# Splitting the last normalisation between two engines, and a bias product in three bf16 parts

## The diff under test

GpSimd, which had nothing to do behind its last gather, normalises tiles 4 to 6 of each of the first six batches, and ScalarE tiles 0 to 3; the last batch stays as it was. The biases are broadcast into SBUF early, and VectorE lays them out in the preamble as three bf16 parts on 96 partitions, so that the bias product and the transpose of the has-edges table are bf16. Eight small bias loads inside the first slots fall away.

```diff
-        node_biases = sb("node_biases", [EB + 1, EB * D])
-        has_edges = sb("has_edges", [P, NEB, EB + 1])
+        node_biases = sb("node_biases", [3 * BP, EB * D], BF16)
+        has_edges = sb("has_edges", [P, NEB, 3, BP], BF16)
...
+            sp.dma_start(bias_b[:, 0, :], b_e.partition_broadcast(P)).then_inc(biases_loaded, 16)
+            sp.dma_start(bias_b[:, 1, :], bias.partition_broadcast(P)).then_inc(biases_loaded, 16)
             sp.dma_start(some_i, dst[0:NPT * LEAD * P]...
...
             for b in range(NEB - 1):
                 sp.wait_ge(out_ready, b + 1)
+                sp.wait_ge(pool_normed, b + 1)
...
+            for b in range(NEB - 1):
+                sc = scales[:, b % 2, :, :]
+                pool.wait_ge(norm_scalars_ready, b + 1)
+                for k in range(HALF, EB):
+                    last = nc.gpsimd.tensor_scalar(node_rows(b)[:, k, 0:D], node_rows(b)[:, k, HF:EX],
+                                                   sc[:, RSTD, k:k + 1], sc[:, NMR, k:k + 1], ALU.mult, ALU.add)
+                last.then_inc(pool_normed, 1)
...
-                nc.tensor.transpose(ps_st[1][0:EB + 1, 3 * P:4 * P], has_edges[:, b, :], ident[:, :]).then_inc(means_turned, 1)
+                nc.tensor.transpose(edges_turned, has_edges[:, b, :, :].rearrange("p s k -> p (s k)"), ident_b[:, :]).then_inc(means_turned, 1)
...
-                for k in range(EB if b < NEB - 1 else 4):
+                for k in range(HALF):
                     last = nc.scalar.activation(node_rows(b)[:, k, 0:D], node_rows(b)[:, k, HF:EX], ACT.Identity,
...
-            pre.done(nc.vector.memset(has_edges[:, :, EB:EB + 1], 1.0))
-            nc.vector.memset(node_biases[:, :], 0.0).then_inc(biases_cleared, 1)
+            pre.done(nc.vector.memset(has_edges[:, :, :, :], 0.0))
...
             pre.done(nc.vector.tensor_tensor(er_parts[:, 2, :], er_parts[:, 1, :], top(er_parts[:, 1, :]), ALU.subtract))
+
+            dve.wait_ge(biases_loaded, 32)
+            pre.done(nc.vector.memset(has_edges[:, :, :, EB:EB + 1], 1.0))
+            pre.done(nc.vector.tensor_tensor(bias_places[:, :], ident[:, 0:EB + 1], ident[:, BP:BP + EB + 1], ALU.add))
+            pre.after()
+            pre.done(nc.vector.tensor_tensor(bias_places[:, :], bias_places[:, :], ident[:, 2 * BP:2 * BP + EB + 1], ALU.add))
+            pre.after()
+            placed = [piece(n)[0:3 * BP, :] for n in (5, 6, 7)]
+            pre.done(nc.vector.tensor_tensor(placed[0]..., ALU.mult))
+            pre.after()
+            pre.done(nc.vector.scalar_tensor_tensor(out=placed[0]..., op0=ALU.mult, op1=ALU.add))
+            pre.after()
+            for n in range(2):
+                pre.done(nc.vector.tensor_tensor(placed[n + 1], placed[n], top(placed[n]), ALU.subtract))
+                pre.after()
+            for n in range(3):
+                pre.done(nc.vector.tensor_copy(node_biases[n * BP:(n + 1) * BP, :], top(placed[n])[n * BP:(n + 1) * BP, :]))
+            pre.after()
             dve.wait_ge(table_placed, 6)
...
                 if b >= 2:
                     dve.wait_ge(out_ready, b - 1)
+                    dve.wait_ge(pool_normed, b - 1)
```

More of the change, by code:

```diff
@@ L92, in gat_layer @@
     EB = 7
+    BP = 32
     NEB = NT // EB
@@ L164, in gat_layer @@
         wa = sb("wa", [P, 2, D])
-        node_biases = sb("node_biases", [EB + 1, EB * D])
-        has_edges = sb("has_edges", [P, NEB, EB + 1])
-        has_edgesT = sb("has_edgesT", [EB + 1, 2, P])
+        node_biases = sb("node_biases", [3 * BP, EB * D], BF16)
+        has_edges = sb("has_edges", [P, NEB, 3, BP], BF16)
+        has_edgesT = sb("has_edgesT", [3 * BP, 2, P], BF16)
+        bias_b = sb("bias_b", [P, 2, D])
+        bias_places = sb("bias_places", [P, EB + 1])
         inv_deg = sb("inv_deg", [P, NT, 2])
@@ L304, in gat_layer @@
         sums_added = sem("sums_added")
-        biases_cleared = sem("biases_cleared")
+        we_loaded = sem("we_loaded")
         fin_loaded = [sem(f"fin_loaded{n}") for n in range(NEB)]
@@ L321, in gat_layer @@
         tail_normed = sem("tail_normed")
+        pool_normed = sem("pool_normed")
         out_stored = sem("out_stored")
@@ L341, in gat_layer @@
         meansT = [flat_Sb[:, 0:EB * D], flat_G[:, FIRST_FREE + 2 * W2:FIRST_FREE + 2 * W2 + EB * D]]
+        edges_turned = ps_st[1][0:3 * BP, 3 * P:3 * P + P // 2].bitcast(BF16)
         fin_banks = [[ps_x, ps_f], [ps_e, ps_t], ps_main]
@@ L349, in gat_layer @@
         STD, RSTD, NMR = range(3)
+        HALF = 4
         def columns(engine, table, m, n, most, pitch=MC):
@@ L396, in _ @@
             sp.dma_start(node_table[NXC * XC * P:N, :], stage[0:TAIL, NT - 1, 0:TW]).then_inc(table_stored, 16)
-            sp.dma_start(we_sb[:, :], w_e[:, :]).then_inc(biases_loaded, 16)
+            sp.dma_start(we_sb[:, :], w_e[:, :]).then_inc(we_loaded, 16)
             sp.wait_ge(tables_ready, 1)
@@ L411, in _ @@
                 load_ef(m, m, True)
[L412 to L416, removed]
             with sp.Fori(0, (NM - RING) // RING) as i:
@@ L711, in add_edges @@
                 last.then_inc(edge_part_done, 1)
-            pe.wait_ge(biases_loaded, 16 + (EB + 1) * 16)
+            pe.wait_ge(we_loaded, 16)
             clear(fin_banks[0])
@@ L875, in turned_edges @@
                     nc.scalar.activation(meansT[b % 2][:, k * D:e * D], ps_st[n][:, 0:(e - k) * D], ACT.Copy).then_inc(turned_means_placed, 1)
-                nc.scalar.activation(has_edgesT[:, b % 2, :], ps_st[1][0:EB + 1, 3 * P:4 * P], ACT.Copy).then_inc(turned_means_placed, 1)
+                nc.scalar.activation(has_edgesT[:, b % 2, :], edges_turned, ACT.Copy).then_inc(turned_means_placed, 1)
             def root(b):
@@ L1024, in _ @@
             pre.done(nc.vector.tensor_tensor(er_parts[:, 2, :], er_parts[:, 1, :], top(er_parts[:, 1, :]), ALU.subtract))
+            dve.wait_ge(biases_loaded, 32)
[5 more added lines that the diff above has]
+            placed = [piece(n)[0:3 * BP, :] for n in (5, 6, 7)]
+            pre.done(nc.vector.tensor_tensor(placed[0].rearrange("p (k d) -> p k d", d=D),
+                                             bias_b[0:3 * BP, 0, :].unsqueeze(1).to_broadcast([3 * BP, EB, D]),
+                                             bias_places[0:3 * BP, 0:EB].unsqueeze(2).to_broadcast([3 * BP, EB, D]), ALU.mult))
+            pre.after()
+            pre.done(nc.vector.scalar_tensor_tensor(out=placed[0].rearrange("p (k d) -> p k d", d=D),
+                                                    in0=bias_b[0:3 * BP, 1, :].unsqueeze(1).to_broadcast([3 * BP, EB, D]),
+                                                    scalar=bias_places[0:3 * BP, EB:EB + 1],
+                                                    in1=placed[0].rearrange("p (k d) -> p k d", d=D), op0=ALU.mult, op1=ALU.add))
+            pre.after()
[5 more added lines that the diff above has]
+            pre.after()
             dve.wait_ge(table_placed, 6)
@@ L1206, in node_scales @@
                 ep.done(nc.vector.tensor_scalar(inv_deg[:, k:e, 1:2], cnt, 1.0, None, ALU.add))
-                ep.done(nc.vector.tensor_scalar(has_edges[:, k // EB:e // EB, 0:EB],
-                                                A[:, k:e, ONE].rearrange("p (b k) -> p b k", k=EB), 1.0, None, ALU.min))
+                ep.done(nc.vector.tensor_scalar(has_edges[:, k // EB:e // EB, :, 0:EB],
+                                                A[:, k:e, ONE].rearrange("p (b k) -> p b k", k=EB).unsqueeze(2)
+                                                .to_broadcast([P, (e - k) // EB, 3, EB]), 1.0, None, ALU.min))
                 ep.done(nc.vector.tensor_scalar(A[:, k:e, EX:ROW], A[:, k:e, EX:ROW], DEN_FLOOR, None, ALU.max))
@@ L1268, in _ @@
                 norm_scalars(b)
-            for k in range(4, EB):
+            for k in range(HALF, EB):
                 sc = scales[:, (NEB - 1) % 2, :, :]
```

## The computation

```python
hf = nfeat @ W_fc                                   # N x 128, 8 heads of 16
e = leaky_relu(el[src] + er[dst], 0.2)
ex = exp(e - segment_max(e, dst)[dst])
agg = segment_sum((ex / denom[dst])[:, :, None] * h[src], dst)
gat = agg.reshape(N, H * D) + bias
sfeat = hf / (indeg + 1.0)[:, None]
ef = efeat @ W_e + b_e
h_e = segment_sum(ef, dst) / maximum(indeg, 1.0)[:, None]
return layernorm(x + gat + sfeat + h_e)
```

## Where the time went without the edit

| what | value |
|---|---|
| time, median of 3 runs | 1098.19 us (1097.73 to 1099.85) |
| profiled execution: own time; span | 1100.4 us; 1098.6 us |
| busy: TensorE, VectorE, ScalarE, GpSimd | 811.7, 707.6, 525.3, 758.9 us |
| GpSimd's gathers (L481), count and mean | 766, 952 ns each |
| GpSimd's idle time ended by VectorE's products (L1173) | 1.5 us in 5 waits, 0.3 us the longest |
| chain that ended last, by engine | GpSimd 49%, issue 32%, TensorE 6% |
| VectorE tensor_tensor 128x896 f32 (L1217), mean | 1063 ns |
| VectorE cast 128x896 f32 (L1001) | 0.63 us |
| last bank cleared ahead of the finalisation's own products (L693) | 1048.18 us, 0.59 us |

### Its profile

How to read it: one execution, slowest core, us unless ns; L and a number is a source line. 1 busy time by engine, 2 the same in 40 slices (tenths; PEclk the granted TensorE clock), 3 DMA queues, 4 the chain that set the end, 5 groups by cost and what they waited for, 6 DMA issues and landing times.

```text
span 1098.6 us, 32436 instructions
## 1 busy us (share of the span) xinstructions
PE 811.7 (74%) x8160; PEld 676.4 (62%) x8162; DVE 707.6 (64%) x2555; ACT 525.3 (48%) x2368; POOL 758.9 (69%) x806
## 2 busy tenths in 40 slices
PE   5665867867777857877786869688688777686896
PEld 5654756656665646666665657566566656575753
DVE  4685765756755746756665757566666657575876
ACT  3753534545534534544444435444445445453377
POOL 6777777777777777777777777777777777774000
PEclk9967886967867876877777787868878788786899
DMA  8554443534444443534444444434444444443912
GB/s 206 149 137 118 106 125 94 133 96 106 123 104 122 126 102 96 129 99 109 117 112 116 105 124 101 127 94 123 104 112 117 110 119 104 122 104 87 248 37 85
DMA packets 179533, 127.73 MB, mean 116 GB/s; under 512 B 27700, under 2 KB 166754, under 8 KB 179378
## 3 DMA queue, kind: packets, MB, share of 16 engines
q1 hardware_dynamic: 150962, 69.88, 22.7%
q0 software_dynamic: 25248, 54.90, 21.6%
q10 hardware_dynamic: 3168, 1.57, 0.5%
HBM read 119.64 MB, written 6.60 MB: 115 GB/s over the span
## 4 chain that ended last, share of the span: by engine, by line
POOL 49%; issue 32%; PE 6%; ACT 4%; DVE 4%; POOLq 3%; DMA 1%; DVEq 1%; ACTq 0%; SPq 0%
POOL G L481 48%; POOLq L504 3%; PE ps_pair L609 3%; DVE rows L1173 1%; PE ps_t L586 1%; ACT acc L885 1%; ACT ST L779 1%; POOL rows L492 1%; ACT el_now L792 1%; PE ps_st L637 1%; DMA G<-node_table,srcT 0%; DMA S<-src 0%; ACT ps_x L866 0%; DVE halves L1236 0%; ACT Sb L875 0%
## 5 line engine op out<-in xcount | busy, mean ns | idle before, releaser
L481 POOL DMA_INDIRECT G<-node_table,srcT x766 | 729.2, 952 | 233.7 <-issue 230.6
L609 PE MATMUL ps_pair<-rows,S 128*128 128x265 f32 x1664 | 464.6, 446 | 0.0
L609 PEld LDWEIGHTS ps_pair<-rows,S 128*128 128x128 f32 x1664 | 372.2, 227 | 80.2
L779 ACT ACTIVATE ST<-ps_st 128x1024 bf16<-128x1024 bf16 x104 | 105.8, 1018 | 279.7 <-PE ps_st L637 269.7
L586 PE MATMUL ps_t<-nodes,ST 128*128 128x16 bf16 x2496 | 80.5, 190 | 161.1 <-issue 159.9
L792 ACT ACTIVATE el_now<-G 128x8 f32 x832 | 94.2, 201 | 187.9 <-POOLq L474 172.0
L1173 DVE TENSOR_TENSOR rows<-G,ps_e 128x128 f32<-128x128 f32 x832 | 169.3, 282 | 22.2 <-ACT ps_e L815 21.2
L586 PEld LDWEIGHTS ps_t<-nodes,ST 128*128 128x128 bf16 x2496 | 75.8, 103 | 170.8 <-issue 170.8
L1033 DVE TENSOR_TENSOR Sb<-ps_e,dlocT 128x2048 bf16<-128x2048 f32 x52 | 118.8, 2284 | 0.2 <-ACT ps_e L771 0.2
L1141 DVE TENSOR_TENSOR zz<-el_now,ps_t 128x128 f32<-128x128 f32 x52 | 14.8, 285 | 139.3 <-PE ps_t L586 109.2
L786 ACT ACTIVATE nodes<-er_parts 128x24 f32 x832 | 99.5, 232 | 0.0
(11 more groups left out here) (264 smaller groups left out, 809.0 us busy)
## 6 DMA issues: line engine op xcount, KB each, us to landing
rows<-edge_attr SPq DMA_DIRECT2D x832, 64.0 KB
G<-node_table,srcT POOLq DMA_INDIRECT x766
node_table<-acc SPq DMA_DIRECT2D x12, 272.0 KB
out<-acc SPq DMA_DIRECT2D x6, 448.0 KB
G<-x SPq DMA_DIRECT2D x4, 448.0 KB, 6.4
G<-node_table SPq DMA_DIRECT2D x4, 448.0 KB, 6.6
acc<-x ACTq DMA_DIRECT2D x6, 256.0 KB, 7.0
acc<-x SPq DMA_DIRECT2D x6, 256.0 KB, 8.6
```

The lines of the kernel that those rows point to most:

```text
L481: nc.gpsimd.indirect_dma_start(out=place, out_offset=None, in_=table, in_offset=bass.IndirectOffsetOnAxis(ap=srcT[:, t:t + 1], axis=0)).th ...
L609: nc.tensor.matmul(o, S[:, r, c, :], rows[:, r, c, 0:ROW], start=c == 0, stop=True, skip_group_check=True).then_inc(columns_summed, 1)
L779: nc.scalar.activation(ST[:, h * (MC // 2):(h + 1) * (MC // 2), :].rearrange("p c n -> p (c n)"), ps_st[h][:, :].bitcast(BF16), ACT.Copy). ...
```

## A guess before measuring

GpSimd's gathers were taken to bound the kernel to about 1004 us, then ScalarE's rounds the finalisation's batches 0 to 4. Gains 3.8 + 1.3 - 0.4 = 4.7 us gave 1093.5 us, range 1091.0 to 1096.8.

## On the chip

About level: a run takes 0.39% less time than it did.

| | before | after |
|---|---|---|
| time, median of 13 runs each | 1099.17 us (1097.73 to 1101.88) | 1094.24 us (1092.82 to 1097.29) |
| ratio to before, 95% interval | | 0.9961 (0.9952 to 0.9969), or 4.3 us less (3.4 to 5.3) |
| profiled execution: own time; span | 1100.4 us; 1098.6 us | 1094.05 us; 1092.2 us |

The forecast was 1093.5 us in a range of 1091.0 to 1096.8. The time came out within the range, but not all of the terms that add up to it did what was said.

What follows compares the result with a forecast made beforehand.

Steps and rivals of the forecast that it cites:

- The rounds: Finalisation, batches 0 to 4: three tiles less on ScalarE makes VectorE's 5.54 us round the bound; 3.8 us gained over four intervals.
- the last interval: Finalisation, batches 5 and 6: they already follow VectorE and gain nothing.
- Later batches have TensorE to spare: Finalisation after the first merge: the shorter bias product gains nothing more, since TensorE has time to spare there.
- About 1.3 us goes, once: Way to the first merge: two bf16 passes of about 0.4 us replace f32 pieces holding TensorE 1050.20 to 1051.90 us.
- The preamble: Before slot 0: about 7 us new VectorE work against 4.76 us idle; the 2 us over is absorbed by the gather-bound loop.
- the forecast had 0.4 us: Preamble: layout copies that slow a few GpSimd gathers may cost 0.4 us.
- the forecast 4.7 us: Whole kernel: total gain, 3.8 us from intervals plus 1.3 us at the first merge less 0.4 us for gathers.

## Afterwards

### Why the prediction was right, and where a step of it was not

**Main cause: two rounds were shortened together.** The change moves three of seven tiles of the normalisation from ScalarE to GpSimd and makes the bias product on TensorE a bf16 one. The finalisation turns in rounds, one per batch, on several engines at once. In the kernel before, ScalarE's was the longest, 6.51 us; TensorE's took 5.83 us when it ran freely, and VectorE's 5.45 us. Moving three tiles to GpSimd shortens the first, the bf16 bias product the second. Either alone brings nothing clear; both together bring the whole gain:

| kernel | normalisations apart, first three batches | first bank cleared to last normalisation starts | time against before |
|---|---|---|---|
| before | 6.51 us | 50.2 us | |
| GpSimd's tiles alone | 5.84 us | 50.4 us | -0.9 us (-2.6 to +0.9) |
| bias product alone | 6.53 us | 50.2 us | +0.7 us (-1.0 to +2.3) |
| both (the change) | 5.45 us | 45.8 us | -4.3 us (-5.3 to -3.4) |
| both, four tiles on GpSimd | 5.45 us | 45.4 us | -3.3 us (-4.4 to -2.2) |
| both, layout in the preamble twice | 5.45 us | 45.8 us | -2.3 us (-3.3 to -1.2) |

(The clearing of the first PSUM bank is TensorE's first work in the finalisation. The two columns of intervals are read from one trace each. In the first trace of the kernel before the row of the first bank's clearing is missing; 1043.26 us is taken, as far ahead of the second bank's at 1043.47 us as in the other traces.)

**The rounds: right in size.** The forecast was that three tiles less on ScalarE would make VectorE's round of 5.54 us the bound, a gain of 3.8 us over four intervals. Measured: 1.06 us for each of three intervals and 1.14 us for the fourth, 4.3 us in all; the last interval gave another 0.2 us, 3.94 instead of 4.13 us, where the forecast had nothing. That VectorE bounds the first three is shown by the fourth tile given to GpSimd: ScalarE's part fell from 1.65 to 1.26 us and these intervals stayed at 5.45 us.

**"Later batches have TensorE to spare": wrong.** The prediction counted the bias product once, ahead of the first merge, and left it out of the rounds. With GpSimd's tiles alone and the f32 product kept, every merge waited for TensorE: rounds of 5.84 us, and the last two normalisations 4.79 and 4.97 us after their forerunners instead of 3.93 and 3.94 us in the changed kernel. From the first normalisation to the last that kernel took 32.6 us and the changed one 29.6 us; 3.0 us of the gain in the rounds thus needs the cheaper product. The trace of the kernel before held the warning in its timeline of TensorE, which had no wait between these two rows:

```profile
1054.44 1.02 PE L699 MATMUL ps_e<-G,ident 128*128 128x512 f32 x2
...
1060.27 1.67 PE L699 MATMUL ps_pair<-G,ident 128*128 128x512 f32 x4
```

From one batch's skip products to the next one's it took 5.83 us, which is more than VectorE's round.

**"About 1.3 us goes, once" at the first merge: it did not.** The product did shrink from 1.70 to 0.4 us. But the first merge came 10.64 us behind the first bank's clearing, against 10.50 and 10.51 us in two further traces of the kernel before. TensorE's granted clock was 1.00 there in all three traces of before; in the changed kernel it was 0.57 from 1047 to 1050 us, after a pause of a little over 2 us in which TensorE waited for ScalarE, and a pair of skip products took 1.92 us instead of 1.02 us. With GpSimd's tiles alone, where the clock fell in the same place, the f32 product led to 12.20 us over the same way, so the bf16 product is worth an estimated 1.6 us at such a clock (12.20 less 10.64 us), and the clock took it. Whether the change brings the fall about is not settled: GpSimd's tiles alone, which change nothing on TensorE up to there, had it too, and the traces differ already ahead of the finalisation (see the last section).

**The preamble: absorbed for the most part, but dearer in gathers than said.** The forecast had 7 us of layout on VectorE, 2 us of them beyond its idle time. The layout took 7.0 us (46.05 to 53.08 us), and the first slot's products came at 75.82 us, 3.2 us later than the 72.60 us of the trace that the forecast was read from. But that trace says little by itself. In the second and third traces of the kernel before, VectorE's idle time at this place was 7.24 and 5.45 us instead of 4.76 us, and the first slot's products came at 76.45 and 73.68 us. The second trace's timeline of VectorE:

```profile
53.66 0.09 DVE L1026 MEMSET rows<- 128x32 f32 x1 [7.24 <-ACT startT L764]
```

With the layout done twice the first slot came another 6.9 us later, and the time rose by 2.0 us by the ratios, so the gather-bound loop hides most of such a delay. The gathers that ran beside the layout's multiply pass and its copies took 1.62 and 1.34 us instead of 0.95 us, 1.1 us together, where the forecast had 0.4 us, taken from no row. The same two gathers took 1.75 us and 1.34 or 1.35 us in each of the three other kernels with the layout, and 0.94 or 0.95 us in each of the four traces without it. That these gathers are what passes on to the end is argued and not shown: the last gather began at 1003.04 us in the changed kernel and between 1001.97 and 1004.04 us in the traces of the kernel before, and with the layout done twice one more slowed gather accounts for 0.86 of the 2.0 us. The Trainium skill, in "SBUF — State Buffer", section "SBUF: two separate sides", says that VectorE, in some of its operations, and GpSimd contend for a shared pair of ports, which is an exclusive lock, and that a locked-out GpSimd cannot write the descriptors of its transfers. The trace agrees only in part: the two slowed gathers began inside a VectorE pass, but so did the one at 49.92 us, inside the subtractions from 48.77 to 51.04 us, and it took 0.94 us; no run here isolates the lock.

**The sum.** From the parts, 4.4 us less in the finalisation and 1.1 us more in the preamble make 3.3 us, just under the 3.4 to 5.3 us that was measured. The kernel with four tiles on GpSimd fits this account within its interval (4.8 less, 1.1 more, 3.3 measured), and so do the one with the bias product alone (0, 1.1 more, 0.7 more measured) and the one with the layout twice (4.4 less, 2.0 more, 2.3 measured). The missing 1 us of the change is open; that eight small bias loads fall away was not tried by itself. So it was in part luck that the total came within 0.4 us of the forecast 4.7 us: the first merge gave 1.4 us less than said and the gathers cost 0.7 us more, the intervals gave 0.7 us more, and 1 us is unexplained. TensorE's round, which the forecast left out, did no harm only because the change happens to shorten it too.

### What to carry to other kernels

In a stage that turns in rounds, write down the free-running round of every engine, not only of the longest: the second longest says how much the relief of the first can bring, and whether a second edit must come with it. Try such edits together before dropping one that brings nothing alone; here each alone was within a microsecond of nothing, and both gave 4.3 us. Work that hides in one engine's idle time may still slow another beside it, so look at that one's rows too.

### What the runs showed of the hardware

TensorE's granted clock fell from 1.00 to 0.50 in the first batch in all five kernels that differ from the one before, and in none of that one's three traces, after pauses of much the same length (2.12 us of waiting in the kernel with GpSimd's tiles alone and in all three traces of the kernel before). The bf16 bias product's saving in the first batch, an estimated 1.6 us, was lost to that. The traces differed already ahead of it, in a part of the slots that the change leaves as it was: in the 2 us that begin 6 us ahead of the first bank's clearing TensorE was busy throughout in all eight, its granted clock was rising from 0.50 to 1.00, and the mean was 0.61, 0.62 and 0.65 in the three traces of the kernel before and 0.77 to 0.94 in the five others. So, counted from the first bank's clearing, the clock had risen earlier in the traces in which it then fell. What sets the time of the rise is not known from these traces.

GpSimd normalised three tiles of 128x128 f32 in 1.31 us and four in 1.74 us, about 0.44 us a tile, where ScalarE took about 0.41 us and VectorE did three in 0.86 us. The VectorE passes that ran beside it kept their lengths: 0.69 and 0.55 us for the two pieces of a merge and 1.45 us for the seven statistics, before and after. VectorE's passes over the whole 128x896 accumulator ran when GpSimd was done, so nothing is shown of these.
